# A state scan laid out as 32 channels x 4 states, its inflow product on GpSimd, its sums on TensorE, and a third score buffer for attention

### Which function is being tuned?

```
x = x + L0(groupnorm(x));  x = x + L1(groupnorm(x))

L0:  u, z = split(in_proj @ xs)            # 384 channels each
     u = silu(conv1d(snake(u)) + b)
     dt, B, C = split(x_proj @ u)          # 12, 16, 16 rows
     delta = softplus(dt_proj @ dt + b);   A = -exp(A_log)    # A: [384, 16]
     for t:  h[d, n] = exp(delta[d, t] * A[d, n]) * h[d, n] + delta[d, t] * u[d, t] * B[n, t]
             y[d, t] = sum_n h[d, n] * C[n, t]
     y = gate(snake(y + u * Dskip), z);  3x3 depthwise filter;  output projections
L1:  q, k, v = split(depthwise3x3(w_qkv @ x + b) + b);  q, k = l2norm(q), l2norm(k)
     out = w_proj @ (softmax(q^T k * temperature) v) + b
```

### What does the change do?

The scan of all four images uses one function, `scan_and_attend`, with no attention units for image 0; attention without a scan is `attend_alone`. A tile now holds 32 channels x 4 states on its 128 partitions, 512 columns wide. delta and delta\*u are loaded four times over (once for each state row), and B and C are loaded with each row on 32 partitions. Work goes in pairs of tiles: GpSimd forms the inflow of both tiles in one instruction of 1,024 columns, VectorE scans each tile in SBUF and multiplies both by C in one instruction, TensorE sums the four states and four state groups with a 128 x 32 folding matrix into PSUM, and VectorE adds u\*Dskip once per block. The decays stand in an SBUF ring of four. PSUM that the states held goes to a third score buffer. The projection also computes delta\*u and stores it, in buffer sets of three instead of four views.

```diff
@@ scan_and_attend
-        att = Attention(ph, keep, dram, b, units, *((2, 1) if scan else (3, 2)))
+        att = Attention(ph, keep, dram, b, units, 3, 1)
+        NB = NSC * DB                   # 24 blocks
+        PB = NGRP * JB // 2             # 8 pairs to a block
+        PAIRS = NB * PB
+        TILES = 2 * PAIRS
+        GROUPS = NB * NGRP
+        HG, LAG, DA = 3, 6, 4
+        dbu = ph.sb("dbu", [128, 3, 2, SC])
+        h = ph.sb("h", [128, 2, 2, SC])
+        hc = ph.sb("hc", [128, HG, JB, SC])
+        da = ph.sb("da", [128, DA, SC])
+        sums = ph.ps("y", [128, SC])
-            h = ph.ps("h", [128, 3, BANK])
...
+            for tile, name in ((du, "du"), (dl, "delta")):
+                src = dram[name][m, :, cols].rearrange("(j d) l -> d j l", d=CHAN)
+                for n in range(NPER):
+                    sp.dma_start(tile[n * CHAN:(n + 1) * CHAN, i % 2, :, :], src)
...
             @block.tensor
+                def sum_states(k):
+                    i, q = divmod(k, NGRP)
+                    pe.wait_ge(hc_ready, 2 * k + 2)
+                    if q == 0 and i >= 1:
+                        pe.wait_ge(y_ready, i)
+                    for j in range(JB):
+                        mm = pe.matmul(sums[j * CHAN:(j + 1) * CHAN, :], keep["fold"][:, :], hc[:, k % HG, j, :],
+                                       start=(q == 0), stop=(q == NGRP - 1))
+                    mm.then_inc(summed, 1)
                 for g in range(NG):
+                    while done < GROUPS and JB * (done + 1) + LAG <= TILES * g // NG:
+                        sum_states(done)
+                        done += 1
                     att.tensor(pe, g)
...
             @block.scalar
-                    act.activation(da[:, s % 3, :], delta[:, j % 2, m, :], ACT.Exp, ...)      # 1,024 columns
+                    act.activation(da[:, s % DA, :], dl[:, i % 2, 2 * e + k, :], ACT.Exp, ...)  # 512 columns
...
             @block.gpsimd
-                    pool.tensor_tensor(y[:, j % 2, m, cols], y[:, j % 2, m, cols], hc[:, s % 3, cols], ALU.add)
+                    if w >= 3:
+                        pool.wait_ge(h_ready, 2 * (w - 3) + 2)
+                    pool.tensor_tensor(dbu[:, w % 3, :, :], du[:, i % 2, 2 * e:2 * e + 2, :],
+                                       bm[:, c % 2, q:q + 1, :].to_broadcast([128, 2, SC]), ALU.mult)
...
             @block.vector
-                    dve.tensor_tensor(h[:, q % 3, :], du[:, j % 2, m, cols], bc[:, a % BCS, 0, cols], ALU.mult)
-                    dve.tensor_tensor_scan(h[:, q % 3, :], da[:, s % 3, cols], h[:, q % 3, :], carry[:, col:col + 1], ...)
-                    dve.tensor_tensor(hc[:, s % 3, cols], h[:, q % 3, :], bc[:, a % BCS, 1, cols], ALU.mult)
+                    dve.tensor_tensor_scan(h[:, w % 2, k, :], da[:, s % DA, :], dbu[:, w % 3, k, :], first, ...)
+                    dve.tensor_tensor(hc[:, w // 2 % HG, 2 * e:2 * e + 2, :], h[:, w % 2, :, :],
+                                      cm[:, c % 2, q:q + 1, :].to_broadcast([128, 2, SC]), ALU.mult)
+                    dve.scalar_tensor_tensor(y[:, i % 2, :], u[:, i % 2, :], keep["inner"][:, 2, m:m + 1], sums[:, :],
+                                             ALU.mult, ALU.add)
@@ layer0_project
+                def weigh_u(q):
+                    dve.wait_ge(delta_ready, q + 1)
+                    dve.tensor_tensor(buf[2], buf[1], u_c[:, m, c * TC:(c + 1) * TC], ALU.mult).then_inc(du_ready, 1)
@@ build
-        scan_alone(nc, keep, dram)
+        scan_and_attend(nc, keep, dram, 0, [])
```

More of the change, by code:

```diff
@@ L34 @@
 VROW = 64
+CHAN = 32
+NPER = 128 // CHAN
+NGRP = NST // NPER
+JB = 128 // CHAN
+SC = 512
+NSC = L // SC
 SHIFT_FREE = 60.0
@@ L111, in setup @@
         ]
+        NLOADS = len(loads) + NPER + NPER * JB
+        a_view = keep["a"][:, :].rearrange("p (m q j) -> p m q j", m=DB, q=NGRP)
+        a_src = io["a_log"].rearrange("p m (q i) -> p m q i", i=NPER)
+        for i in range(NPER):
+            rows = slice(i * CHAN, (i + 1) * CHAN)
+            loads.append((keep["fold"][rows, :], io["ident"][0:CHAN, 0:CHAN]))
         with nc.Block() as block:
@@ L117, in _ @@
                     sp.dma_start(dst, src).then_inc(loaded, 16)
+                for i in range(NPER):
+                    for j in range(JB):
+                        sp.dma_start(a_view[i * CHAN:(i + 1) * CHAN, :, :, j], a_src[j * CHAN:(j + 1) * CHAN, :, :, i],
+                                     allow_slow_non_contiguous=True).then_inc(loaded, 16)
             @block.tensor
             def _(pe):
-                pe.wait_ge(loaded, 16 * len(loads))
+                pe.wait_ge(loaded, 16 * NLOADS)
                 for m in range(DB):
@@ L284, in layer0_project @@
         pads, conv, u_ready = ph.sem("pads"), ph.sem("conv"), ph.sem("u_ready")
-        z_stored = [ph.sem("z_stored0"), ph.sem("z_stored1")]
+        z_stored = [ph.sem(f"z_stored{i}") for i in range(4)]
         xp_done, dbl_ready = ph.sem("x_proj_done"), ph.sem("dbl_ready")
@@ L297, in layer0_project @@
         NSETS = 4
-        views = [[t[:, r, i * TC:(i + 1) * TC] for i in range(4)] for t in (u_raw, u_c) for r in range(2)]
+        flat = [u_raw[:, r, i * TC:(i + 1) * TC] for r in range(2) for i in range(4)] + [soft[:, i, :] for i in range(4)]
+        views = [flat[3 * i:3 * i + 3] for i in range(NSETS)]
         conv_b, dt_b = keep["inner"][:, 0, :], keep["inner"][:, 1, :]
@@ L522, in _ @@
                         finish(i)
+                    for i in (q - 2, q - 1) if q >= 2 else ():
+                        weigh_u(i)
                     for i in (q, q + 1) if q < NQ else ():
@@ L671, in read_by_scalar @@
         act.activation(*self.sums(i), ACT.Copy).then_inc(self.o_ready, 1)
[L674 to L724, removed]
@@ L726, in scan_alone, with attend_alone @@
+def attend_alone(nc, keep, dram, b, units):
+    with Phase(nc, "mix") as ph:
+        att = Attention(ph, keep, dram, b, units, 3, 2)
+        NU = len(units)
         with nc.Block(no_gpsimd_drain=True) as block:
@@ L729, in _ @@
             def _(sp):
[L730 to L746, removed]
+                for i in range(1, NU):
+                    att.store(sp, i - 1)
+                    if i + 1 < NU:
+                        att.load(sp, i + 1)
+                att.store(sp, NU - 1)
+                att.end(sp)
             @block.tensor
             def _(pe):
-                pe.wait_ge(prepared, 1)
@@ L751, in _ @@
[L751 to L766, removed]
+                for g in range(att.steps):
+                    att.tensor(pe, g)
@@ L795, in _ @@
+                for g in range(att.steps):
+                    att.scalar(act, g)
+            @block.gpsimd
+            def _(pool):
+                att.ones_beside_v(pool)
             @block.vector
             def _(dve):
-                def inflow(s):
-                    j, n, m, a = split(s)
-                    if n == 0:
-                        i = DB * j + m
-                        dve.wait_ge(chunk_in[j % 2][m], 32 * (j // 2 + 1))
-                        if j >= 2:
-                            dve.wait_ge(dbu_ready, (j - 1) * NS)
-                        dve.tensor_tensor(du[:, j % 2, m, :], delta[:, j % 2, m, :], u[:, j % 2, m, :],
-                                          ALU.mult).then_inc(du_ready, 1)
-                        dve.wait_ge(du_ready, i + 1)
-                    dve.wait_ge(bc_in[a % R], 32 * (a // R + 1))
-                    if s >= R:
-                        dve.wait_ge(h_ready, s - R + 1)
-                    dve.tensor_tensor(dbu[:, s % R, :], du[:, j % 2, m, :], bc[:, a % R, 0, :], ALU.mult).then_inc(dbu_ready, 1)
@@ L822, in outflow @@
-                def outflow(s):
-                    a = split(s)[3]
-                    dve.wait_ge(h_ready, s + 1)
-                    if s >= R:
-                        dve.wait_ge(summed, s - R + 1)
-                    dve.tensor_tensor(hc[:, s % R, :], h[:, s % R, :], bc[:, a % R, 1, :], ALU.mult).then_inc(hc_ready, 1)
-                dve.memset(carry[:, :], 0.0)
-                for m in range(DB):
-                    ins = dve.tensor_scalar(skip[:, m, :], keep["ident"][:, :], keep["inner"][:, 2, m:m + 1], None, ALU.mult)
@@ L833, in _, with scan_and_attend @@
-                ins.then_inc(prepared, 1)
-                dve.wait_ge(prepared, 1)
-                for s in range(-1, ALL + 1):
-                    if s + 1 < ALL:
-                        inflow(s + 1)
-                    if 0 <= s < ALL:
-                        recur(s)
-                    if s >= 1:
-                        outflow(s - 1)
-def scan_and_attend(nc, keep, dram, b, scan, units):
+                for i in range(NU):
+                    att.read_by_vector(dve, i)
+def scan_and_attend(nc, keep, dram, b, units):
@@ new lines, in scan_and_attend @@
+        PB = NGRP * JB // 2
+        PAIRS = NB * PB
+        TILES = 2 * PAIRS
+        GROUPS = NB * NGRP
+        PC = DB * PB
```

(213 more changed lines are left out.)

187 lines of the change are left out of this document (39 added, 148 removed).

### What did one profiled run look like?

The page is one execution under the profiler, slowest core; times in us unless marked ns, Lnnn a source line. Parts: engine busy times, 40 slices in busy tenths (PEclk is TensorE's granted clock), DMA queues, the critical chain, the costliest instruction groups (busy, mean ns, idle before and its releaser), DMA issues. The chain is left out here.

```text
span 8209.7 us, 67107 instructions
## 1 busy us (share of the span) xinstructions
PE 6327.1 (77%) x21324; PEld 1984.9 (24%) x21324; DVE 6251.0 (76%) x7075; ACT 4061.9 (49%) x4132; POOL 1473.4 (18%) x1216
## 2 busy tenths in 40 slices
PE   7566645478888769678888679678888679799998
PEld 2111112222222123222222123222222123222222
DVE  6899988869999978659999978669999888400001
ACT  4222211146777625247777525257777535366663
POOL 0000000004444400004444400004444400000000
PEclk8778766579999989779999889779999889799999
DMA  2322231332332241432332331432332422400002
GB/s 101 123 98 98 85 114 29 80 118 95 109 109 81 86 106 39 122 137 80 108 110 83 96 88 44 117 137 90 106 107 84 122 56 49 105 20 17 9 17 67
DMA packets 273935, 706.11 MB, mean 86 GB/s; under 512 B 116524, under 2 KB 119032, under 8 KB 255192
## 3 DMA queue, kind: packets, MB, share of 16 engines
q1 hardware_dynamic: 248688, 650.03, 26.2%
q10 hardware_dynamic: 24872, 51.61, 2.0%
HBM read 522.23 MB, written 179.31 MB: 85 GB/s over the span
## 5 line engine op out<-in xcount | busy, mean ns | idle before, releaser
L647 ACT ACTIVATE mix_p<-mix_ps_s,keep_temp 128x1024 f32<-128x1024 f32 x1760 | 2061.4, 1196 | 455.5 <-PE mix_ps_s L614 452.0
L614 PE MATMUL mix_ps_s<-mix_q,mix_k 96*128 96x512 f16 x7040 | 1849.9, 386 | 518.7 <-ACT mix_p L647 352.4
L628 PE MATMUL mix_ps_o<-mix_p,mix_v 128*64 128x512 f32 x7040 | 1912.7, 622 | 52.1 <-ACT mix_o L671 45.5
L993 POOL TENSOR_TENSOR mix_y<-mix_y,mix_hc 128x512 f32<-128x512 f32 x1152 | 1458.7, 1266 | 1631.4 <-DVE mix_hc L1049 1631.4
L1035 DVE TENSOR_TENSOR_SCAN mix_ps_h<-mix_da,mix_carry,mix_ps_h 128x512 f32<-128x512 f32 x1152 | 1466.8, 1273 | 1.6 <-ACT mix_da L963 1.2
L614 PEld LDWEIGHTS mix_ps_s<-mix_q,mix_k 96*128 96x128 f16 x7040 | 549.2, 98 | 2410.2 <-issue 1035.5
L963 ACT ACTIVATE mix_da<-mix_delta,keep_a 128x1024 f32<-128x1024 f32 x576 | 661.6, 1149 | 792.0 <-DVE mix_ps_h L1035 791.2
L1022 DVE TENSOR_TENSOR mix_ps_h<-mix_du,mix_bc 128x512 f32<-128x512 f32 x1152 | 908.5, 789 | 1.2
L1546 DVE SCALAR_TENSOR_TENSOR l1pre_qkv<-l1pre_pad,keep_dw,l1pre_qkv 96x2048 f32<-96x2048 f32 x384 | 880.6, 2339 | 3.7
L667 DVE COPY mix_o<-mix_ps_o 113x512 f32<-113x512 f32 x16 | 11.1, 692 | 1035.3 <-PE mix_ps_o L628 1035.3
L764 PE MATMUL scan_ps_y<-scan_hc,keep_ident 128*128 128x512 f32 x768 | 514.5, 806 | 350.3 <-DVE scan_hc L827 350.3
(11 more groups left out here) (175 smaller groups left out, 5231.7 us busy)
## 6 DMA issues: line engine op xcount, KB each, us to landing
mix_bc<-scratch_bc SPq DMA_DIRECT2D x384, 512.0 KB, 4.6
scan_bc<-scratch_bc SPq DMA_DIRECT2D x128, 512.0 KB, 4.7
scratch_u<-l0pre_u_conv SPq DMA_DIRECT2D x12, 2048.0 KB, 6.3
scratch_z<-l0pre_z_silu ACTq DMA_DIRECT2D x12, 2048.0 KB, 6.3
l0post_y_in<-scratch_y SPq DMA_DIRECT2D x24, 1024.0 KB, 6.7
l0post_z_in<-scratch_z SPq DMA_DIRECT2D x24, 1024.0 KB, 8.9
l1pre_inv_b<-scratch_inv SPq DMA_DIRECT2D x32, 768.0 KB, 9.1
mix_delta<-scratch_delta SPq DMA_DIRECT2D x36, 512.0 KB, 8.6
```

The source lines that it names most:

```text
L614: mm = pe.matmul(self.s_ps[:, g % self.s_bufs, cols], self.k[:, kv, t * 128:(t + 1) * 128], self.q[:, qb, part, cols], start=(part == 0), ...
L628: mm = pe.matmul(self.o_ps[half * VROW:(half + 1) * VROW, i % self.o_bufs, :], self.v[:, kv, t, :], self.p[:, g % 3, half * BANK:(half + 1 ...
L647: act.activation(self.p[:, g % 3, :], self.s_ps[:, g % self.s_bufs, :], ACT.Exp, bias=self.keep["temp"][:, 1, h:h + 1], scale=self.keep["t ...
L993: pool.tensor_tensor(y[:, j % 2, m, cols], y[:, j % 2, m, cols], hc[:, s % 3, cols], ALU.add).then_inc(y_done, 1)
```

### How long did it take before?

| | |
|---|---|
| measured time, median of 3 | 8,213.33 us (8,213.08 to 8,215.29) |
| span of the profiled execution | 8,209.7 us |
| busy over the span | PE 77%, DVE 76%, ACT 49%, POOL 18% |

### What did the forecast say?

VectorE was taken to set the time, with its scan and outflow and GpSimd's product excluding each other: 8,213 + 270 (scan alone) + 480 (shared stages) + 60 (projections) = 9,023 us; predicted 9,020, range 8,060 to 9,180.

### Did it help?

Slower: a run takes 5.6% more time than it did.

The changed kernel takes 8,671.59 us (median of four runs, 8,665.51 to 8,678.85) against 8,214.31 us for the kernel before on the same chip: ratio 1.0561, 95% interval 1.0546 to 1.0576, slower by 457 us. The profiled execution's span is 8,677.1 us against 8,209.7.

What follows compares the result with a forecast made beforehand.

Steps and rivals of the forecast that it cites:

- Reading the exclusion from the trace before: Scan stages: VectorE products with two SBUF inputs, 791 ns against 674 under GpSimd's tail, suggest scan, outflow and GpSimd's product exclude each other.
- The price of a pair of tiles: All four scans: 2.4 + 1.2 + 2.45 us one after another, some 5.9 us with overlapping ends; 192 pairs make 1,160 us.
- the scan alone: Scan stage without attention, taken as 890 us before: 1,160 us if engines exclude each other, 270 us more.
- The shared stages: Scan beside 13 attention units, three times, about 1,005 us before: 1,160 us under exclusion, 3 x 160 us more.
- The projections: Projection of four images: twelve more VectorE products of 1.2 us per image add about 60 us in all.
- TensorE as the next bound: Shared stage: 96 groups of folding matmuls, 1 to 2 us each, over 822 us of attention steps, near 980 us.
- The strongest way to the other side: Scan shares SBUF with GpSimd freely: first stage gives back 160 us, shared stages 20 each, kernel about 8,060; chance of faster 0.25.

### Why was the prediction right in direction and mechanism, and too large in size?

**The main cause of the 457 us: VectorE's scans and GpSimd's inflow product run one after the other.** The change put both data inputs of each in SBUF; a scan that started while the product ran took up to 3,226 ns instead of 1,251. With the decays alone moved to PSUM in the first scan stage, and nothing else changed, that stage took 746.3 us instead of 1,105.6; with that done in all four stages the kernel took 7,910.2 us instead of 8,671.6, although attention gave back its third score buffer. With the product back on VectorE, over 200 us more work for it per stage, the kernel still fell to 8,121.1 us. The Trainium skill, "SBUF — State Buffer", says in section "Who interferes with whom" that a VectorE instruction with two SBUF inputs contends with a GpSimd instruction that reads SBUF, and in section "SBUF: two separate sides" that the one that starts first keeps the shared port pair for the whole instruction. The traces agree: the longest scan with both inputs in SBUF took 3,226 ns, with one in PSUM 1,285 ns.

- **Reading the exclusion from the trace before: right, on thin evidence.** The step was that the two-SBUF products of before took 791 ns instead of 674 and 1,315 instead of 1,206 where GpSimd's tail lay under them, while the outflow with an input in PSUM stayed at 675. The timeline of before shows how short that tail was:

```profile
2399.05 1.26 POOL L993 TENSOR_TENSOR mix_y<-mix_y,mix_hc 128x512 f32<-128x512 f32 x1 [1.29 <-DVE mix_hc L1049]
...
2400.08 0.79 DVE L1022 TENSOR_TENSOR mix_ps_h<-mix_du,mix_bc 128x512 f32<-128x512 f32 x1
```

GpSimd's addition ends at 2,400.31, 0.23 us after the VectorE product starts, and the product is 0.12 us longer. After the change nearly the whole product lies in the scan's way, and the wait is 1.9 us. An overlap of 0.23 us could not tell a full exclusion from two engines that slow each other; the traces after the change did.
- **The price of a pair of tiles (two scans, one outflow, one inflow product) one after another: 5.9 us forecast, 5.57 measured.** In the scan alone, one outflow started at 601.95 us and the next at 607.52. The product was taken at 2.45 us and is 2.34, and successive instructions overlap by more at their ends than was allowed. For 192 pairs that is 63 us less than forecast. So the scan alone took 1,105.6 us, 54 less than the 1,160 forecast, though its first scan began 30 us after the stage's start (16 us before the change). It grew by 204 us where 270 were forecast; 12 us of that gap are the start and end of the stage before, which the 890 us taken for it left out (902 in all).
- **The shared stages: +160 us each forecast, +96 in the first and +87 a round (shared stage and projections) in the two that followed.** This was the largest miss, some 200 us in three stages. The stage before was taken as 1,005 us, without the 30 us in which it fills its buffers, and compared with a forecast of 1,160 us that contained its start; whole, it was 1,037 us, and after 1,133. The cheaper pair made up the rest.
- **The projections: +60 us in four images for an added VectorE product forecast, none measured.** This step failed. The added product is there: between the scan alone and the first shared stage VectorE's busy time rose from 577.41 to 590.16 us. But the stretch became 4 us shorter: VectorE's waits for ScalarE in the part that makes delta fell from 28.7 to 9.8 us, so the work lies where the engine had been idle. The same change regrouped the buffers of that part and their waits, and no run separates the two.
- **TensorE as the next bound, near 980 us: right, with two errors that cancelled.** The folding matmuls were put at 1 to 2 us a group. Its busy time in the shared stage was 966.71 us against 846.34 before, 1.25 us a group, but at a granted clock of 0.92 against 0.96. With the product on VectorE the clock was 0.97 and the same matmuls took 925.89 us, 0.83 us a group, less than forecast. What the forecast left out is a wait of 58 us at the stage's start for attention's first load of v. With the decays in PSUM in all stages busy time and this wait made 987 of the 992 us that the shared stage then took.
- **The strongest way to the other side, about 8,060 us if scan and product share SBUF freely:** they don't, as every run with both in SBUF shows. What free scans would be worth was put too small: the run that freed them by moving the decays to PSUM took 7,910 us, though the outflow still held the product. Its first shared stage was 45 us shorter than before (992 against 1,037), where 20 were forecast.

Together: 270 + 480 + 60 = 810 us forecast; measured 204 + 96 + 2 x 87 = 474 us, less 6 us elsewhere, in the two profiled executions, 457 between the medians. The direction and the mechanism held; the size came out at little more than half. The range of 8,060 to 9,180 us reached from free overlap to full exclusion, so that the time fell within it says little; the mechanism was borne out by the traces and runs.

### What carries over to other kernels?

Before giving GpSimd a product that reads SBUF, count the SBUF inputs of what VectorE runs at the same time: here, with two, the scans and the product added up to 5.6 us a pair, and the record showed both engines as busy. Look for it in the trace of before, in the minimum against the median of a VectorE line with two SBUF inputs; a tenth of a microsecond there was the tip of the whole length here. Then try one of VectorE's inputs in PSUM, even at the price of shorter rings: here a ring of two decays in PSUM (7,910 us) beat a ring of four in SBUF (8,672 us). The score buffer given up for it had been worth nothing in the changed kernel (8,673 us without it); what a third one would be worth once the scans are free was not tested. Without that room, the product left on VectorE (8,121 us) was still better than on GpSimd.

### What did the runs show that was not expected?

- Waiting is recorded as the instruction's own time. In the changed kernel VectorE is recorded busy for 1,053.80 of 1,105.60 us, while the same 600 instructions need 699.23 us when the scans are free; only the spread of a single line (minimum 1,251, median 1,284, maximum 3,226 ns) gives it away, and the median hides it. Busy time that fills a stage doesn't by itself name the engine that bounds it.
- The order of start decides who waits. The outflow, which starts 0.15 us ahead of the product, never took over 1,219 ns, though it too has two SBUF inputs; the product behind it took 3.25 us instead of 2.34. With the decays in PSUM, where GpSimd ran five products back to back at the start of the scan alone, an outflow that came behind one of them took 3.39 us.
- Four folding matmuls with a 128 x 32 matrix each, eight instructions of 512 float32 columns, are recorded at 1.07 us in all, from first start to last end at a granted clock of 1.00. That is about as much as the four instructions of an attention step with a 128 x 64 matrix each (1.08 us).
- With the product halved GpSimd's record still was 2,154 ns, of which the outflow's hold is about 0.9 us; a shorter product doesn't shorten that part.
